# The last batch's tail: spread reciprocals by a product, split the output product, move the quantising, follow it tile by tile

**Profiler page.** How to read it: one execution, slowest core, us unless ns; L and a number is a source line. 1 busy time by engine, 2 the same in 40 slices (tenths; PEclk the granted TensorE clock), 3 DMA queues, 4 the chain that set the end, 5 groups by cost and what they waited for, 6 DMA issues and landing times. The chain is left out here.

```text
span 1625.6 us, 21215 instructions
## 1 busy us (share of the span) xinstructions
PE 1297.0 (80%) x6125; PEld 715.0 (44%) x6126; DVE 1189.5 (73%) x2673; ACT 870.6 (54%) x1848; POOL 361.2 (22%) x230
## 2 busy tenths in 40 slices
PE   3788788877778777653999958999899999999552
PEld 1344345434444443353999923236224522632331
DVE  3999999999999999653333334682887578477676
ACT  2889888888888889410111213543455256235321
POOL 2211300120012000004000040850571076037200
PEclk8989978997999899856999979999999999999775
DMA  7666743474347433096011160020011001001100
GB/s 207 181 185 184 211 126 131 143 198 120 135 143 200 124 107 127 1 339 225 32 39 35 32 219 22 0 53 13 0 27 27 26 0 30 23 14 27 27 13 14
DMA packets 102788, 152.83 MB, mean 94 GB/s; under 512 B 8736, under 2 KB 64240, under 8 KB 101296
## 3 DMA queue, kind: packets, MB, share of 16 engines
q1 hardware_dynamic: 97264, 144.01, 29.8%
q0 software_dynamic: 1984, 4.72, 1.0%
q10 hardware_dynamic: 3456, 3.15, 0.6%
HBM read 115.80 MB, written 10.88 MB: 78 GB/s over the span
## 5 line engine op out<-in xcount | busy, mean ns | idle before, releaser
L454 ACT ACTIVATE a_prob<-a_prob,a_neg_max 128x512 f32<-128x512 f32 x512 | 366.8, 719 | 55.6 <-DVE a_neg_max L558 48.6
L558 DVE CUSTOM_DVE_ANT_0 a_prob<-a_bank,a_mask 128x512 f32<-128x512 f32 x512 | 338.3, 681 | 5.3 <-PE a_bank L350 5.3
L350 PE MATMUL a_bank<-a_k_packed,a_q_packed 96*128 96x512 bf16 x512 | 195.1, 417 | 126.6 <-DVE a_neg_max L558 112.2
L576 DVE SCALAR_TENSOR_TENSOR a_attn<-a_prob,a_coef 128x512 f32<-128x512 f32 x256 | 203.9, 797 | 5.1 <-PE a_bank L350 2.7
L1587 ACT ACTIVATE c_prob<-c_prob 128x1024 f32<-128x1024 f32 x128 | 134.7, 1056 | 121.7 <-DVE c_prob L1686 121.0
L1686 DVE TENSOR_SCALAR c_prob<-c_scores 128x1024 f32<-128x1024 f32 x128 | 153.4, 1212 | 54.6 <-PE c_scores L1319 53.1
L359 PE MATMUL a_bank<-ident,a_attn 128*128 128x128 f32 x1024 | 172.4, 295 | 7.8 <-ACT a_attnT L462 7.8
L359 PEld LDWEIGHTS a_bank<-ident,a_attn 128*128 128x128 f32 x1024 | 131.0, 151 | 98.6 <-issue 44.5
L350 PEld LDWEIGHTS a_bank<-a_k_packed,a_q_packed 96*128 96x128 bf16 x512 | 51.7, 101 | 239.3 <-DVE a_neg_max L558 210.7
L1269 POOL TENSOR_TENSOR c_key_sum<-c_key_sum,c_prob 128x1024 f32<-128x1024 f32 x64 | 151.9, 2374 | 8.8 <-POOL c_key_sum L1269 4.0
L462 ACT COPY a_attnT<-a_bank 128x512 f32<-128x512 f32 x256 | 145.5, 569 | 12.1 <-PE a_bank L359 12.0
(11 more groups left out here) (254 smaller groups left out, 1888.1 us busy)
## 6 DMA issues: line engine op xcount, KB each, us to landing
a_mask<-in_mask_Bx16xSxS_ff_dram SPq DMA_DIRECT2D x64, 1024.0 KB, 5.3
b_w_all<-in_L_ffn_W_dram SPq DMA_DIRECT2D x16, 1024.0 KB, 15.6
a_k_packed<-a_part SPq DMA_DIRECT2D x96, 128.0 KB, 4.3
a_q_packed<-a_part SPq DMA_DIRECT2D x96, 128.0 KB, 5.4
c_recip_b<-c_recip_d SPq DMA_DIRECT2D x16, 512.0 KB, 5.7
x_sorted<-zeros SPq DMA_DIRECT2D x26, 128.0 KB, 5.5
b_x_slots<-x_sorted SPq DMA_DIRECT2D x26, 128.0 KB, 2.0
b_y_sorted<-b_y_slots ACTq DMA_DIRECT2D x24, 128.0 KB, 1.7
```

The lines of the kernel that those rows point to most:

```text
L350: pe.matmul(score_ps[n % 4][:, :], q_packed[:, hm, q * P:(q + 1) * P], k_packed[:, hm, :], start=True, stop=True).then_inc(S["scores"], 1)
L454: act.activation(tile, tile, ACT.Exp, bias=neg_max[:, h % 2, q, m:m + 1], scale=-1.0, accum_out=row_sum[:, h % 2, m, q:q + 1]).then_inc(S[ ...
L558: dve.tensor_tensor_reduce(prob[:, h % 2, q, m, :], score_ps[(u * MAPS + m) % 4][:, :], mask[:, h % 2, q, :], -1.0, 3.0e38, ALU.add, ALU.m ...
L576: dve.scalar_tensor_tensor(out=attn[:, h % 2, q, :], in0=prob[:, h % 2, q, 1, :], scalar=coef[:, h % 2, q:q + 1], in1=prob[:, h % 2, q, 0, ...
```

**Starting point.**

| what | value |
|---|---|
| time, median of 3 runs | 1629.19 us (1626.7 to 1629.3) |
| the profiled execution's own time | 1627.39 us |
| its span in the profile | 1625.6 us |
| 1510 to 1533 us: TensorE / VectorE busy, granted clock | 7.23 / 15.69 us, 0.75 |
| 1533 to 1551 us | 17.44 / 7.71 us, 0.84 |
| 1551 to 1570 us | 5.36 / 16.78 us, 0.72 |
| 1570 to 1595 us | 9.73 / 20.80 us, 0.64 |
| 1595 to 1626 us | 9.29 / 16.30 us, 0.56 |

**Task.**

```python
def _L1_xattn_ref(...):
    ...
    attn = jnp.clip(attn, -11.0, 11.0)
    attn = jax.nn.softmax(attn, axis=-1)
    out = jnp.einsum('bhns,bhsd->bhnd', attn, v)
    out = out.transpose(0, 2, 1, 3).reshape(b, n, INNER)
    return out @ Wo + bo

def _L1_ffn_ref(x, w1, conv_w, conv_b, w2):
    def act_quant(x):
        scale = 127.0 / jnp.clip(jnp.max(jnp.abs(x), axis=-1, keepdims=True), 1e-05)
        return jnp.clip(jnp.round(x * scale), -128, 127) / scale
    ...
    h = bit_linear(x, w1)                       # quantises x, then the product with ternary w1
    h = depthwise_conv1d(h.transpose(0, 2, 1), conv_w, conv_b)
    h = h.transpose(0, 2, 1)
    h = jax.nn.silu(h)
    return bit_linear(h, w2)                    # quantises h by each token's maximum, then w2
...
    x = x + _L1_xattn_ref(_layernorm(x, axis=-1), ctx_1024, ...)
    x = x + _L1_ffn_ref(_layernorm(x, axis=-1), ...)
```

**Change tried.** For the last batch alone, the second half of the reciprocals is spread by a product on TensorE with a matrix of ones and zeros (`pick`), which GpSimd builds once, and VectorE scales the values straight from PSUM. The output product is split by pairs: the first four pairs of all four token blocks are added up in four banks (`score_ps`) before the spreading, the other four after it. The tail's activations go to a buffer of their own (`act2`), so half of the quantising of the batch ahead moves behind tiles 1 and 3 of the tail, and the products down move behind the wide products of tiles 4 and 5. The last product goes hidden tile by hidden tile over four banks. The maximum over the last four tiles is taken in steps (three tiles, then the last), and the last store is made in two halves.

```diff
+        act2 = prob[:, 1, :, :, :].rearrange("p k m n -> p (k m) n")
+        def act_of(b):
+            return act2 if b is BATCH else act_h
...
-        DOWN_AFTER = (0, 2)
+        DOWN_AFTER = (4, 5)
...
-                    spread_recip(b, 1)
+                    if not last:
+                        spread_recip(b, 1)
...
-                store(BATCH)
+                for half in range(2):
+                    sp.wait_ge(S["bank_read"], use(BATCH, Y + half) + 1)
+                    tiles = slice((BATCH - 1) * TOK_TILES + 2 * half, (BATCH - 1) * TOK_TILES + 2 * half + 2)
+                    sp.dma_start(out.rearrange("b (q p) d -> p (b q) d", p=P)[:, tiles, :], x_res[:, tiles, :]).then_inc(T["stored"], 16)
...
+                def last_out(q, pairs):
+                    for k in pairs:
+                        mm = pe.matmul(score_ps[:, q, 0:DIM], oT[:, k, q * P:(q + 1) * P], wo[:, k, :], start=k == 0, stop=k == PAIRS - 1)
+                    if pairs[-1] == PAIRS - 1 and q % 2:
+                        mm.then_inc(S["wo_mm"], 1)
+                def spread_last(g):
+                    b = BATCH - 1
+                    if g == HALF_PAIRS:
+                        pe.wait_ge(S["pick_ready"], 1)
+                        pe.wait_ge(S["recip_ready"], 2 * BATCH)
+                        pe.wait_ge(S["evicted"], BATCH * PAIRS)
+                    if g >= HALF_PAIRS + 2:
+                        pe.wait_ge(S["normed"], b * PAIRS + g - 1)
+                    pe.matmul(value_ps[:, g % 2, :], pick[:, g % HALF_PAIRS, :], recip[:, :], start=True, stop=True).then_inc(S["recip_spread"], 1)
...
-                        project_out(b, 0)
-                        turn_top(b)
-                        project_out(b, 1)
+                        pe.wait_ge(S["clipped"], BATCH * STEPS)
+                        pe.wait_ge(S["normed"], b * PAIRS + HALF_PAIRS)
+                        for q in range(TOK_TILES):
+                            last_out(q, range(HALF_PAIRS))
+                        for g in range(HALF_PAIRS, PAIRS):
+                            spread_last(g)
+                        pe.wait_ge(S["normed"], BATCH * PAIRS)
+                        for q in range(TOK_TILES):
+                            last_out(q, range(HALF_PAIRS, PAIRS))
+                            if q == 1:
+                                turn_top(b)
                         turn_spread(b, "up_spread", UP)
...
-                down(BATCH, 0)
-                down(BATCH, 1)
+                pe.wait_ge(S["tail_read"], H + HID_TILES)
+                for f in range(HID_TILES):
+                    pe.wait_ge(S["hq_ready"], (BATCH - 1) * HID_TILES + f + 1)
+                    for q in range(TOK_TILES):
+                        mm = pe.matmul(score_ps[:, q, 0:DIM], hq(f, act2)[:, q * P:(q + 1) * P], w2T[:, f, :], start=f == 0, stop=f == HID_TILES - 1)
+                        if f == HID_TILES - 1 and q % 2:
+                            mm.then_inc(S["bank_written"], 1)
...
+                def top_tail():
+                    dve.wait_ge(S["silu"], (BATCH - 1) * HID_TILES + HID_TILES - 1)
+                    own.done(dve.tensor_reduce(top[:, 1, :], act2[:, 4:HID_TILES - 1, :].rearrange("p f n -> p n f"), AX.X, ALU.max,
+                                               apply_absolute_value=True))
+                    own.wait()
+                    do(dve.tensor_tensor(top[:, 0, :], top[:, 0, :], top[:, 1, :], ALU.max))
+                    dve.wait_ge(S["silu"], BATCH * HID_TILES)
+                    do(dve.scalar_tensor_tensor(out=recip[:, :], in0=act2[:, HID_TILES - 1, :], scalar=-1.0, in1=act2[:, HID_TILES - 1, :],
+                                                op0=ALU.mult, op1=ALU.max))
+                    dve.tensor_tensor(top[:, 0, :], top[:, 0, :], recip[:, :], ALU.max).then_inc(S["top_done"], 1)
+                def normalise_last(g):
+                    dve.wait_ge(S["recip_spread"], g - HALF_PAIRS + 1)
+                    dve.tensor_tensor(oT[:, g, :], oT[:, g, :], value_ps[:, g % 2, :], ALU.mult).then_inc(S["normed"], 1)
...
+                    if last:
+                        top_half(b, 0)
+                        for g in range(HALF_PAIRS, PAIRS):
+                            normalise_last(g)
+                        top_half(b, 1)
+                        top_both(b)
                         token_scales(b)
...
+                        add_last(0)
+                        add_last(1)
...
+                        quantise(b, range(2))
+                        return
...
-                    if f in (1, 2):
-                        add_ffn(BATCH - 1, f - 1)
+                    if f in (1, 3):
+                        quantise(BATCH - 1, range(2 + f // 2, 3 + f // 2))
+                    if f in (5, 6):
+                        add_ffn(BATCH - 1, f - 5)
                     if f == 6:
                         top_half(BATCH, 0)
...
-                top_half(BATCH, 1)
-                top_both(BATCH)
+                top_tail()
```

More of the change, by code:

```diff
@@ L1098, in cross_attention_and_ffn @@
         pair_ones = sb("pair_ones", [P, HALF_PAIRS, HD])
+        pick = sb("pick", [P, HALF_PAIRS, P])
         recip_d = nc.dram_tensor("c_recip_d", (2 * HALF_PAIRS, SEQ), F32, kind="Internal").ap()
@@ L1123, in cross_attention_and_ffn, with hq @@
         tap_rows, tap_raw = spread[0:HID_TILES, :, :], undo[0:HID_TILES, 0:3 * P]
-        def hq(f):
-            return act_h[:, f // 2, :].bitcast(BF16)[:, (f % 2) * SEQ:(f % 2 + 1) * SEQ]
+        def hq(f, source=None):
+            return (act_h if source is None else source)[:, f // 2, :].bitcast(BF16)[:, (f % 2) * SEQ:(f % 2 + 1) * SEQ]
         names = ("w_in wkv_in ln_in bo_in stats_ready std_ready ones_ready ctx_in lat_ready ctx_ready bo_added "
@@ L1131, in cross_attention_and_ffn @@
                  "ffn_in taps_in w_summed rows_ready tern_ready bank_written bank_read "
-                 "d_stats_ready d_std_ready xq_ready undo_spread wide_scaled centre silu top_done up_spread hq_ready tail_written tail_read").split()
+                 "d_stats_ready d_std_ready xq_ready undo_spread wide_scaled centre silu top_done up_spread hq_ready tail_written tail_read pick_ready recip_spread").split()
         S = {n: sem(n) for n in names}
@@ L1159, in ring @@
             return score_ps[:, n % 4, :]
-        def tile(b, n):
-            return (n + HID_TILES // 2) % HID_TILES if b is BATCH else n
+        act2 = prob[:, 1, :, :, :].rearrange("p k m n -> p (k m) n")
+        def act_of(b):
+            return act2 if b is BATCH else act_h
         def wide_bank(b, f):
@@ L1237, in _ @@
                 over_batches(sp, body)
-                store(BATCH)
-                sp.wait_ge(T["stored"], 16 * BATCH)
+                for half in range(2):
+                    sp.wait_ge(S["bank_read"], use(BATCH, Y + half) + 1)
+                    tiles = slice((BATCH - 1) * TOK_TILES + 2 * half, (BATCH - 1) * TOK_TILES + 2 * half + 2)
+                    sp.dma_start(out.rearrange("b (q p) d -> p (b q) d", p=P)[:, tiles, :], x_res[:, tiles, :]).then_inc(T["stored"], 16)
+                sp.wait_ge(T["stored"], 16 * (BATCH + 1))
             @block.gpsimd
@@ L1272, in body @@
                         s.then_inc(S["summed"], 1)
+                for j in range(HALF_PAIRS):
+                    for m in range(2):
+                        row = HD * m + 16 * j
+                        s = pool.tensor_copy(pick[:, j, m * HD:(m + 1) * HD], ident[:, row:row + 1].broadcast_to([P, HD]))
+                s.then_inc(S["pick_ready"], 1)
                 over_batches(pool, own.over_turns(BATCH - 2, PAIRS * 2, body))
@@ L1371, in free_ring @@
                     if n < 4:
-                        pe.wait_ge(S["clipped"], BATCH * STEPS)
+                        pe.wait_ge(S["wo_added"], BATCH * 2)
                     else:
@@ L1406, in wide @@
                     for k in range(DK):
-                        mm = pe.matmul(wide_bank(b, f), w1T[:, k, tile(b, f) * P:(tile(b, f) + 1) * P], xqT[:, k, :], start=k == 0, stop=k == DK - 1)
+                        mm = pe.matmul(wide_bank(b, f), w1T[:, k, f * P:(f + 1) * P], xqT[:, k, :], start=k == 0, stop=k == DK - 1)
                     mm.then_inc(S["tail_written" if b is BATCH else "bank_written"], 1)
@@ L1551, in centre @@
                     act.wait_ge(S["wide_scaled"], b * HID_TILES + (f + 1 - HID_TILES))
[L1552 to L1555, removed]
+                    act.activation(act_of(b)[:, f, :], wide_bank(b, f), ACT.Identity, scale=taps[:, 1, f:f + 1], bias=taps[:, 3, f:f + 1]
                                    ).then_inc(S["centre"], 1)
@@ L1562, in silu @@
                         act.wait_ge(S["bank_read"], use(b, H + f) + 1)
-                    act.activation(act_h[:, tile(b, f), :], act_h[:, tile(b, f), :], ACT.Silu).then_inc(S["silu"], 1)
+                    act.activation(act_of(b)[:, f, :], act_of(b)[:, f, :], ACT.Silu).then_inc(S["silu"], 1)
```

(67 more changed lines are left out.)

**Effect.** Faster: a run takes 1.1% less time than it did.

| what | before | with the change |
|---|---|---|
| time, median of 4 runs | 1628.7 us (1626.7 to 1629.3) | 1611.23 us (1602.95 to 1614.57) |
| ratio | 1 | 0.9887, 95% interval 0.9847 to 0.9928 |
| the profiled execution: own time, span | 1627.39, 1625.6 us | 1613.37, 1611.6 us |

The kernel became 17.5 us faster by the medians. The spans of the two profiled executions differ by only 14.0 us, because the new one lost 3.9 us in code that the change doesn't touch.

What follows compares the result with a forecast made beforehand. The prediction named no bound for the whole kernel, only VectorE for the convolutions. It summed -12 + 2 - 6.3 - 0.3 = -16.6 us to 1612.6 us, range 1609.0 to 1618.5.

Steps and rivals of the forecast that it cites:

- The output product gains 12 us: Behind the last batch's attention: half the products start near 1518.8 us at the faster rate; end 1538.6 instead of 1550.7 us.
- The convolutions lose 2 us: Tail's convolutions, bound by VectorE: products down behind tiles 4 and 5 make 6.3 us of stalls against 4.8 before.
- The last product gains 6.3 us: Kernel's end: tile by tile, only the last two tiles' products remain, about 1.4 us before the first addition.
- The smaller last store gains 0.3 us: Kernel's end: 0.3 us gained from the smaller last store.
- Everything earlier stays: Only three stretches behind the last batch's attention are touched; all code ahead of them stays, with no term in the sum.
- The strongest way to the other side: TensorE at half rate: halves and spreading 4.2 us later, stalls cost 2 us, last products gain nothing: 1635 us; slower 0.03.

**Why the prediction was right in its time, and where its terms were off.**

The forecast was 1612.6 us, and 1611.23 us was measured. That they lie so close is in part luck: the four runs of the change spread over 11.6 us, and the stretches behind the value products add up to 17.9 us of gain where 16.6 us was forecast, with terms that were off on both sides. The main cause of the measured gain of 17.5 us lies in the last batch's output product. From the end of the value products to the last addition of that product it took 35.22 us before and 23.87 us after, 11.35 us less. Two things share that about equally. With the reciprocals sent through DRAM again and the product still split, the stretch took 28.53 us; with TensorE's spreading kept and the product not split, 29.38 us. The second cause is the last product, which follows the quantising tile by tile: 17.60 us became 10.85 us, and with that product in two halves again it took 16.04 us.

Point by point:

- *The output product gains 12 us, since half of it starts while TensorE has hardly been idle and so runs at the faster rate.* Right in mechanism; 11.35 us were measured. The 16 products of the first half took 7.14 us where 7.0 was forecast, at a granted clock of 1.00 and behind an idle time of 1.37 us, against 9.74 us before for as many products behind a wait of 15.96 us. TensorE's granted clock was 0.66 in the stretch of that wait. The Trainium skill's page "TensorE: Matmul & The Clock Gate" (section "Loop structure matters more than you think") says that a long wait for a DMA between products lets the clock fall and that back-to-back products keep it up; this case's traces agree (0.66 against 1.00).
- The missing 0.65 us is made of small rows. The first half was forecast to start 2.65 us behind the value products and started 3.15 us behind them, and the spreading took 3.64 us instead of 3.5. The second half with the turning of the maxima took 8.5 us where 8.4 was forecast; in it TensorE waited 0.62 us ahead of the turning, because VectorE's second maximum (3.62 us) began only behind the last scaling.
- *The convolutions lose 2 us, by 6.3 us of stalls against 4.8.* Right; 2.4 us were lost, by 6.92 us of stalls against 4.78. Moving the quantising between the convolutions brought nothing, as it is the same engine's work: without the stalls the stretch is 30.3 us before and 30.6 us after. The loss was the place of the products down in TensorE's queue: with the two products moved behind tiles 6 and 7 the stretch took 30.44 us instead of 37.51 us, and the kernel 1604.53 us, against 1631.09 us of the kernel before on the same chip.
- *The last product gains 6.3 us, since only the last two tiles' products remain behind the quantising.* Right in mechanism; 6.75 us. The forecast left 1.4 us of products ahead of the first addition, and it took 0.95 us from the last products' start to the addition. How much that is worth hangs on the clock: with the product in two halves again only 5.2 us were lost, since its second half took 1.92 us at a granted clock of 1.00, where it took 3.48 us before.
- *The smaller last store gains 0.3 us.* Too small: 1.15 us, the end after the last addition went from 3.71 to 2.56 us. It stayed at 2.55 us with the last product in two halves again; no run puts the single store back.
- The step that the prediction left out of its sum is the maximum over the tail's last four tiles. Taken as three tiles first, while ScalarE finishes the fourth, it gave 1.05 us: a wait of 0.70 us for ScalarE went, 3.62 us became 1.90 us, and two steps of 0.69 us came in. No run takes this part back alone. Together with the store that is 1.9 us more than forecast, and with the 0.45 us of the last product it more than makes up for the 1.05 us by which the output product and the convolutions fell short.
- *Everything earlier stays.* True of the code, apart from the matrix that GpSimd builds once, but not of each execution's time. The profiled one reached the end of the value products 3.9 us later than the one before, with granted clocks of 0.94 and 0.89 between 1020 and 1060 us and 0.91 between 1180 and 1200 us, where 1.00 stood before. The medians' 17.5 us are near the 17.9 us of the tail alone; one pair of spans (14.0 us) would have misled.
- *The strongest way to the other side, TensorE at half rate all through.* It didn't come; the granted clock was 1.00 from 1520 to 1544 us.

**What to carry to other kernels.**

Where an engine's queue is in order, look at what a long product stands in front of: the same two products cost 6.92 us of another engine's waiting behind tiles 4 and 5, and none behind tiles 6 and 7. The trip through DRAM on the path cost twice here, by its own 8.9 us and by the clock that TensorE gave up in the wait (8 products took 6.08 us behind it, and 3.47 us at a granted clock of 1.00). Work that fills the wait and a product in its place both helped, and each brought about half. When executions of one kernel differ by much of what the change is worth (11.6 us of 17.5 here), count stretches from a common event in the traces.

**What the runs showed that was not expected.**

- The maximum over three tiles (128x1536 to 128x512) took 1.90 us, that over four (128x2048 to 128x512) 3.62 us in the same trace: 1.24 against 1.77 ns for an element, with the same step of one tile between the elements reduced. Why the fourth tile costs so much wasn't tried.

```profile
1582.52 3.61 DVE L1846 TENSOR_REDUCE c_top<-c_prob 128x512 f32<-128x2048 f32 x1
...
1589.53 1.90 DVE L1749 TENSOR_REDUCE c_top<-c_prob 128x512 f32<-128x1536 f32 x1
```

- The runs of the change spread over 11.6 us and those with the products behind tiles 6 and 7 over 8.0 us, while the kernel before stayed within 2.6 us (4 runs) and 1.9 us (7 runs). The fastest run of the change (1602.95 us) has a mean granted clock of 0.920, the slowest (1614.57 us) 0.909. In the profiled one the lower clock lay in code that the change leaves alone; what makes it differ from run to run stays open.
